# Three stacked copies per transfer instead of one, a fifth buffer of probabilities, and a new order of work

**Profile.** One profiled execution on the slowest core, in us unless ns is written; L12 is line 12 of the kernel. 1 busy time (PEld: TensorE's weight loads), 2 busy tenths in 40 slices (PEclk: granted clock), 3 DMA queues, 4 the chain that ended last, 5 costly groups with the idle time before them and its releaser, 6 DMA issues.

```text
span 168.5 us, 4294 instructions; the slowest of 8 cores (159.2 to 168.5 us)
## 1 busy us (share of the span) xinstructions
PE 142.8 (85%) x1344; PEld 107.5 (64%) x1344; DVE 106.6 (63%) x203; ACT 93.6 (56%) x158; POOL 84.0 (50%) x151
## 2 busy tenths in 40 slices
PE   5766996989890999999916999999999998999970
PEld 2345885766650655565505775666779997899960
DVE  6856959845660577989980089884304689667533
ACT  5994743464744605698700668898976531344400
POOL 6489740003240580465630086897998475125611
PEclk9999999999997555999985899999999999999996
DMA  3740212121589222224990000000000000000101
GB/s 110 200 127 31 73 43 95 47 82 64 112 302 258 89 71 81 71 71 85 99 314 7 0 4 0 4 0 6 0 4 2 4 2 0 0 4 0 62 4 62
DMA packets 9349, 10.90 MB, mean 65 GB/s; under 512 B 1776, under 2 KB 7472, under 8 KB 9328
## 3 DMA queue, kind: packets, MB, share of 16 engines
q1 hardware_dynamic: 9328, 10.63, 22.6%
HBM read 5.97 MB, written 0.52 MB: 39 GB/s over the span
## 4 chain that ended last, share of the span: by engine, by line
PE 38%; SPq 35%; issue 9%; DMA 7%; DVE 4%; ACT 3%; POOL 1%; DVEq 1%; POOLq 0%; ACTq 0%
SPq L280 32%; PE ps L325 15%; DMA stage<-w2T 7%; PE ps L466 6%; PE ps L448 5%; PE ps L532 4%; PE ps L543 3%; ACT Ks L561 2%; PE ps L420 1%; PE ps L435 1%; POOL wqkv_lo L910 1%; DVE mp L787 1%; DVE hid L866 1%; PE ps L508 1%; PE ps L479 1%
## 5 line engine op out<-in xcount | busy, mean ns | idle before, releaser
L787 DVE TENSOR_REDUCE mp<-ps 128x2 f32<-128x1024 f32 x32 | 38.3, 1221 | 22.6 <-PE ps L426 20.1
L568 ACT ACTIVATE Pt<-ps 128x1024 f32<-128x1024 f32 (+3 forms) x48 | 37.7, 815 | 13.0 <-PE ps L448 12.8
L991 POOL TENSOR_SCALAR_AFFINE_SELECT Pt<-Pt 128x256 f32<-128x256 f32 x32 | 12.9, 415 | 28.3 <-ACT Pt L568 28.0
L420 PE MATMUL ps<-Ks,Qs 64*128 64x512 f32 (+1 forms) x96 | 22.8, 479 | 4.7 <-ACT Pt L568 4.2
L448 PE MATMUL ps<-Qs,Ks 64*128 64x256 f32 (+3 forms) x192 | 21.9, 315 | 1.0 <-DVE mp L787 0.7
L466 PE MATMUL ps<-Pt,Vg 128*32 128x256 f32 (+3 forms) x384 | 22.5, 347 | 0.0
L325 PE MATMUL ps<-wqkv_hi,w_hi 128*128 128x256 f32 x128 | 22.1, 286 | 0.1
L448 PEld LDWEIGHTS ps<-Qs,Ks 64*128 64x128 f32 x192 | 15.6, 196 | 10.0 <-issue 8.7
L325 PEld LDWEIGHTS ps<-wqkv_hi,w_hi 128*128 128x128 f32 x128 | 18.1, 191 | 0.4 <-issue 0.2
L910 POOL TENSOR_TENSOR kT_lo<-hid,kT_hi 128x256 fp32r<-128x256 f32 x16 | 11.8, 743 | 12.6 <-ACT kT_hi L561 12.5
L420 PEld LDWEIGHTS ps<-Ks,Qs 64*128 64x128 f32 x96 | 10.8, 209 | 9.4 <-issue 8.6
(11 more groups left out here) (131 smaller groups left out, 286.5 us busy)
## 6 DMA issues: line engine op xcount, KB each, us to landing
Ks<-kT_hi SPq DMA_DIRECT2D x28, 64.0 KB, 2.4
stage<-x SPq DMA_DIRECT2D x4, 256.0 KB, 5.3
stage<-w1T SPq DMA_DIRECT2D x1, 1024.0 KB, 7.7
stage<-w3T SPq DMA_DIRECT2D x1, 1024.0 KB, 10.8
stage<-w2T SPq DMA_DIRECT2D x1, 1024.0 KB, 11.5
Ks<-kT_lo SPq DMA_DIRECT2D x14, 64.0 KB, 2.4
Qs<-qT_hi SPq DMA_DIRECT2D x28, 32.0 KB, 2.0
xq_s<-xq SPq DMA_DIRECT2D x1, 512.0 KB, 9.2
```

Of the source, the lines that this page charges most:

```text
L420: mm = nc.tensor.matmul(banks[:, half, at:at + w], Qs[rows, 2 * g + pp, i * P:(i + 1) * P], Ks[rows, 2 * g + pp, k0:k0 + w], start=True, s ...
L568: nc.scalar.activation(Pt[:, t % PBUF, :, 0:w].rearrange("p (a f) q -> p f a q", f=2), ring(("S", t))[:, :, 0:2 * w].rearrange("p f (a q) ...
L787: nc.vector.tensor_reduce(mp[:, 2 * pair:2 * pair + 2, slot], banks, AX.X, ALU.max, negate=True).then_inc(m_red, 1)
L991: nc.gpsimd.affine_select(out=diagonal, in_=diagonal, compare_op=ALU.is_ge, fill=0.0, base=1, pattern=[[0, HG], [2, P // 2]], channel_mult ...
```

**Timings so far.**

| | us |
|---|---|
| time, median of 3 (lowest to highest) | 171.37 (169.43 to 171.74) |
| the profiled execution's own time | 169.99 |
| its span, slowest core (core 2) | 168.5 |
| spans of the eight cores | 159.2 to 168.5 |
| TensorE busy (share of span) | 142.8 (85%) |
| VectorE, ScalarE, GpSimd busy | 106.6, 93.6, 84.0 |
| mean granted TensorE clock, core 2 | 0.931 |

**Computes.**

```
h    = LN(x);  q, k, v = h Wq^T, h Wk^T, h Wv^T        (16 heads of 16)
attn = softmax(causal(q k^T / 4)) v                     per head
x    = x + LN(attn Wo^T + bo)
h    = LN(x)
u    = silu(h W1^T) * (h W3^T)                          (hidden 1024)
out  = x + LN(fwht(u) W2^T)                             (Walsh-Hadamard, scaled by 1/32)
```

**Change tried.** Keys and queries are now kept as kT and qT with three copies side by side in the order that the stack wants, and one transfer per half, group and chunk moves all three (rows interleaved: head row d, copy r), 48 partitions at once. VectorE writes the second copy of the high part (new unit h, `high_again`). That makes 28 transfers where there were 84. The probabilities get five buffers instead of four; the split output weights (wo) live in the query buffer, so their split waits until all queries are stacked. The size of the DMA scratch area is set to 1024 bytes. ORDER is another one.

```diff
--- before.py
+++ after.py
@@ -46,7 +46,7 @@
 FIRST = [min(t for t, step in enumerate(STEPS) if step[0] == u) for u in range(len(UNITS))]
 LAST = [max(t for t, step in enumerate(STEPS) if step[0] == u) for u in range(len(UNITS))]
 BOUNDED = [t for t, step in enumerate(STEPS) if step[4]]
-PBUF = 4
+PBUF = 5
 WARM_UP = 16
 HID = 4
 DOWN = (0, 4, 6, 8)
@@ -54,18 +54,19 @@
 WEIGHTS = (1, 0, 2)
 
 ORDER = """
-f3 e0 e1 s0 s1 n0 n1 w1 B0 q0 B1 f0 f1 q1 w0 i1 e2 i0 J1-0 s2 s3 n2 J0-0 w2 I1 f2 I0 C0 P0 K0 n3 K1 P1 M0-0 M0-1 M0-2 B2 B3
-q2 q3 C1 M1-0 J1-1 X0 P2 P3 M1-1 K2 S0 M1-2 S1 J0-1 M2-0 K3 C2 X1 V0 S2 K4 K5 K6 S3 K7 M2-1 K8 M2-2 S4 V1 V2 V3 K9 S5 C3 O0
-S6 M3-0 X2 Tw13-0 V4 Tw13-1 S7 Tw13-2 M3-1 S8 V5 M3-2 S9 K10 V6 V7 K11 M4-0 S10 M4-1 V8 S11 M4-2 M4-3 K12 X3 M4-4 V9 S12
-M4-5 M4-6 C4 K13 S13 K14 O1 K15 V10 V11 S14 M5-0 K16 V12 O2 S15 M5-1 Tw13-3 X4 Tw13-4 M5-2 V13 V14 V15 S16 M5-3 O3 S17 M5-4
-S18 V16 M5-5 Tw13-5 K17 S19 M5-6 Tw13-6 V17 K18 V18 M6-0 K19 K20 K21 S20 M6-1 A0 V19 Tw13-7 S21 M6-2 Two-0 S22 V20 C5 M6-3
-M6-4 M6-5 V21 A1 H0 X5 H1 Tfly-0 M6-6 K22 W0 K23 R0-0 C6 S23 S24 M7-0 Tfly-3 S25 K24 V22 V23 Tfly-2 M7-1 S26 M7-2 R0-1 V24
-K25 S27 S28 V25 V26 S29 Z0-0 K26 K27 R0-2 M7-3 K28 K29 Tfly-1 V27 X6 K30 M7-4 S30 K31 V28 Tfly-4 V29 K32 R0-3 Tfly-5 S31 S32
-M7-5 S33 K33 K34 O4 Tfly-6 K35 V30 V31 S34 M7-6 C7 K36 S35 R0-4 V32 V33 R0-5 Z0-1 K37 K38 S36 V34 V35 S37 S38 O5 X7 V36 R0-6
...
+e0 f3 s0 e1 s1 w1 n0 f0 i1 n1 B0 q0 f1 B1 s2 q1 w0 s3 i0 J1-0 w2 h1-0 n2 e2 I1 f2 h0-0 J0-0 I0 P0 n3 C0 M0-0 P1 M0-1 M0-2 K0
+B2 q2 B3 M1-0 K1 q3 J1-1 X0 P2 h1-1 C1 P3 S0 M1-1 M1-2 S1 C2 M2-0 V0 S2 K2 M2-1 S3 K3 X1 M2-2 K4 K5 J0-1 h0-1 S4 M3-0 K6 X2
+Tw13-0 V1 M3-1 K7 V2 C3 V3 S5 M3-2 S6 K8 S7 O0 K9 S8 K10 V4 K11 V5 S9 S10 M4-0 V6 V7 Tw13-1 M4-1 X3 M4-2 V8 S11 M4-3 Tw13-2
+Tw13-3 V9 M4-4 K12 S12 M4-5 V10 S13 M4-6 C4 S14 K13 O1 V11 S15 Tw13-4 M5-0 M5-1 V12 X4 M5-2 V13 S16 K14 M5-3 O2 S17 V14 M5-4
+K15 S18 M5-5 A0 V15 S19 M5-6 Tw13-5 K16 Two-0 V16 M6-0 V17 S20 M6-1 O3 K17 V18 K18 C5 V19 S21 S22 M6-2 A1 K19 M6-3 X5 W0 K20
+K21 Tw13-6 S23 K22 K23 S24 K24 R0-0 M6-4 V20 K25 M6-5 R0-1 K26 Tw13-7 M6-6 H0 C6 Z0-0 H1 R0-2 M7-0 S25 Tfly-0 V21 V22 Tfly-3
+M7-1 V23 Tfly-2 S26 S27 V24 M7-2 S28 K27 V25 R0-3 X6 M7-3 Tfly-1 S29 V26 R0-4 S30 V27 S31 K28 R0-5 S32 K29 M7-4 V28 K30 K31
+Z0-1 V29 S33 M7-5 S34 Tfly-4 K32 O4 Tfly-5 V30 V31 K33 M7-6 C7 S35 K34 S36 Tfly-6 V32 K35 V33 S37 K36 R0-6 S38 K37 K38 O5 L0
...
 """
 
 
@@ -105,7 +106,7 @@
 
 
 def build():
-    nc = bass.Bass("TRN2", target_bir_lowering=False)
+    nc = bass.Bass("TRN2", target_bir_lowering=False, dynamic_dma_scratch_size=1024)
 
     def given(name, shape):
         return nc.dram_tensor(name, shape, F32, kind="ExternalInput").ap()
@@ -133,12 +134,11 @@
         had_s = sb("had_s", [P, P])
         stage = sb("stage", [P, 4096])
         wqkv = [sb(f"wqkv_{n}", [P, 3, KC, D], F32R) for n in ("hi", "lo")]
-        wo = [sb(f"wo_{n}", [P, KC, D], F32R) for n in ("hi", "lo")]
         wo_raw = sb("wo_raw", [P, KC, D])
         w13 = [sb(f"w13_{n}", [P, 2, KC, H], F32R) for n in ("hi", "lo")]
         xT = [sb(f"xT_{n}", [P, KC, S], F32R) for n in ("hi", "lo")]
-        kT = [sb(f"kT_{n}", [P, NC, 2, CH], F32R) for n in ("hi", "lo")]
-        qT = [sb(f"qT_{n}", [P, NC, 2, QCH], F32R) for n in ("hi", "lo")]
+        kT = sb("kT", [P, NC, 3, 2, CH], F32R)
+        qT = sb("qT", [P, NC, 3, 2, QCH], F32R)
         Ks = sb("Ks", [P, PAIRS, S], F32R)
         Qs = sb("Qs", [P, PAIRS, SQ], F32R)
         Vg = sb("Vg", [P, KB, HEADS, 2 * DH])
@@ -170,8 +170,10 @@
         sign_col = [cols_s[:, 4:5], cols_s[:, 5:6]]
         flat = [mcat[:].rearrange("p a i t -> p (a i t)")[:, 0:1].bitcast(F32), mhalf[:, 3:4]]
         w2 = [xT[h][:].rearrange("p k t -> p (k t)").rearrange("p (c d) -> p c d", c=NF) for h in range(2)]
-        aT = [qT[h][:].rearrange("p c m t -> p (c m t)").rearrange("p (k t) -> p k t", k=KC) for h in range(2)]
-        hT = [kT[h][:].rearrange("p c m t -> p (c m t)").rearrange("p (j t) -> p j t", j=NF) for h in range(2)]
+        aT = [qT[:].rearrange("p c s m t -> p (c s m t)")[:, KC * SQ * h:KC * SQ * (h + 1)].rearrange("p (k t) -> p k t", k=KC) for h in range(2)]
+        wo = [qT[:].rearrange("p c s m t -> p (c s m t)")[:, 2 * KC * SQ + KC * D * h:2 * KC * SQ + KC * D * (h + 1)].rearrange("p (k d) -> p k d", k=KC)
+              for h in range(2)]
+        hT = [kT[:].rearrange("p c s m t -> p (c s m t)")[:, NF * HQ * h:NF * HQ * (h + 1)].rearrange("p (j t) -> p j t", j=NF) for h in range(2)]
         nT = [wqkv[0][:].rearrange("p m k n -> p (m k n)")[:, KC * HQ * h:KC * HQ * (h + 1)].rearrange("p (k t) -> p k t", k=KC) for h in range(2)]
         an, x1, yn = wo_raw, xq_s, At
 
@@ -195,7 +197,7 @@
         w_hi, w_lo, wo_hi, wo_lo = sem("w_hi"), sem("w_lo"), sem("wo_hi"), sem("wo_lo")
 
         l_st, l_mv, l_ve, l_rs, l_xn, l_T, l_hi, l_lo = (sem(f"l_{n}") for n in ("st", "mv", "ve", "rs", "xn", "T", "hi", "lo"))
-        proj, proj_hi, proj_lo, v_full, v_out = sem("proj"), sem("proj_hi"), sem("proj_lo"), sem("v_full"), sem("v_out")
+        proj, proj_hi, proj_lo, proj_dup, v_full, v_out = (sem(n) for n in ("proj", "proj_hi", "proj_lo", "proj_dup", "v_full", "v_out"))
         k_in = [[sem(f"k_in{n}_{g}") for g in range(NG)] for n in range(NC)]
         q_in = [[sem(f"q_in{n}_{g}") for g in range(NG)] for n in range(NC)]
 
@@ -271,14 +273,13 @@
 
             def stack_heads(what, c, g):
 
-                raw, to, into, slots, width = ((qT, Qs, q_in, ((0, 1), (2,)), QCH), (kT, Ks, k_in, ((0, 2), (1,)), CH))[what]
-                for h in range(2):
-                    sp.wait_ge((proj_hi, proj_lo)[h], projected(what, c, 1))
-                    for slot in slots[h]:
-                        for half in range(2):
-                            row = 64 * half + 2 + DH * slot
-                            sp.dma_start(to[row:row + DH, 2 * g:2 * g + 2, width * c:width * (c + 1)].bitcast(F32),
-                                         raw[h][64 * half + g:64 * half + 64:NG, c].bitcast(F32)).then_inc(into[c][g], 16)
+                raw, to, into, width = ((qT, Qs, q_in, QCH), (kT, Ks, k_in, CH))[what]
+                sp.wait_ge(proj_dup, PROJECTIONS.index((what, c)) + 1)
+                sp.wait_ge(proj_lo, projected(what, c, 1))
+                for half in range(2):
+                    row = 64 * half + 2
+                    sp.dma_start(to[row:row + 3 * DH, 2 * g:2 * g + 2, width * c:width * (c + 1)].bitcast(F32),
+                                 raw[64 * half + g:64 * half + 64:NG, c].bitcast(F32)).then_inc(into[c][g], 16)
 
             load_x(0)
             load_x(1)
@@ -406,11 +407,11 @@
                         pe.wait_ge(i_out, 4)
                         pe.wait_ge(mask_set, 4)
                     elif half_q == 0 or g == 0:
-                        pe.wait_ge(k_in[half_q][g], 16 * 6)
-                        pe.wait_ge(q_in[half_q][g], 16 * 6)
+                        pe.wait_ge(k_in[half_q][g], 16 * 2)
+                        pe.wait_ge(q_in[half_q][g], 16 * 2)
                     else:
-                        pe.wait_ge(k_in[1][g], 16 * 6)
-                        pe.wait_ge(q_in[1][g], 16 * 6)
+                        pe.wait_ge(k_in[1][g], 16 * 2)
+                        pe.wait_ge(q_in[1][g], 16 * 2)
                 wait_for_banks(("M", u, k))
                 banks = ring(("M", u, k))
                 for pp in (0, 1) if pair is None else (pair,):
@@ -595,13 +596,16 @@
                         act.wait_ge(o_T, u)
                     copy(Ov[:, queries(half)], Vp[:, queries(half)]).then_inc(o_copy, 1)
 
+            def queries_stacked():
+                for g in range(1, NG):
+                    act.wait_ge(q_in[0][g], 16 * 2)
+                for g in range(NG):
+                    act.wait_ge(q_in[1][g], 16 * 2)
+
             def output_hi(n):
                 half, k = divmod(n, KC)
                 if n == 0:
-                    for g in range(1, NG):
-                        act.wait_ge(q_in[0][g], 16 * 6)
-                    for g in range(NG):
-                        act.wait_ge(q_in[1][g], 16 * 6)
+                    queries_stacked()
                 act.wait_ge(a_T, n + 1)
                 copy(aT[0][:, k, queries(half)], Tp[:, queries(half)]).then_inc(a_hi, 1)
 
@@ -612,9 +616,9 @@
             def hidden_hi(n, j):
                 if j == 0 and n == 0:
                     for g in range(1, NG):
-                        act.wait_ge(k_in[0][g], 16 * 6)
+                        act.wait_ge(k_in[0][g], 16 * 2)
                     for g in range(NG):
-                        act.wait_ge(k_in[1][g], 16 * 6)
+                        act.wait_ge(k_in[1][g], 16 * 2)
                 elif j == 0:
                     act.wait_ge(f_down, 2)
                 act.wait_ge(f_h, NF * n + j + 1)
@@ -640,7 +644,8 @@
                     copy(w13[0][:, m, k, cols], w13_raw[:, m, k, cols]).then_inc(w13_hi, 1)
                 elif which == "wo":
```

(42 more changed lines are left out.)

**Outcome.** Faster: a run takes 7.8% less time than it did.

The changed kernel took 158.19 us (median of four executions, 156.74 to 169.44) against 171.5 us before: a ratio of 0.922 (95% interval 0.911 to 0.933), 13.3 us by the medians. Forecast were 158 us.

A forecast was written before the change was run, and what follows sets the result against it. TensorE bounds from 96 us, before that often SyncE's one-by-one transfer issuing. Stops of 4.0 and 5.0 plus 8 us of clock give 17 at most; 13 taken off 171.4 gives 158 us, range 153.5 to 165.5.

The forecast's parts named there:

- The issue cost is per transfer: SyncE's queue: issuing costs 0.6 us per transfer, not per byte, so 56 fewer transfers take 34 us off.
- way to the slower side: Stacking: issue time grows with rows, each 48-row transfer takes three times as long, 173 us; chance of slower 0.04.
- Both stops go: TensorE's stops for late w3T (4.0 us) and w2T (5.0 us) vanish, as both loads arrive in time.
- the first 30 us change little: Start of the kernel: little changes there, one reason for expecting part of the 17 us back as other waits.
- The clock stays up: TensorE, 50 to 68 and 84 to 96 us: 10.2 us of full clock missing, 8 of it lost on work.
- first stop: TensorE stood 4.0 us after ScalarE's split of w1T and w3T waited for w3T; counted as 4.0 us of gain.
- its discount: From 17 us at most to 13, for other waits: VectorE's maxima reductions fill 60 to 88 us almost as densely.
- second stop: TensorE stood 5.0 us for w2T, needed before the Hadamard product; counted as 5.0 us of gain.
- The order and the fifth buffer: Probabilities: the fifth buffer should add under 1 us.
- Stacking ends near 43 us: SyncE's queue: with 34 us of issuing gone, stacking ends near 43 us instead of shortly before 78.
- gated by the weights' split: w2T's load: in before the Hadamard product, held by the weights' split and not by SyncE's queue.
- The copies on VectorE: Four added copies on VectorE, some 3 us, where it has room.

**Why the prediction was right, and where it was not.**

The main cause is SyncE's queue. Before, 84 stacking transfers of 0.6 us each stood ahead of, and between, the loads of the weights; merged three to one, with the order and the four buffers of before, they bring 171 us down to 160.5 (ratio 0.933). The counter-test agrees: the changed kernel with its new order and five buffers, but each stack issued as three transfers, took 170.54 us against 170.78 for the kernel before (ratio 0.998).

**The issue cost is per transfer: right.** A transfer of three times the bytes and rows was issued in 0.60 us, as a small one. The forecast's way to the slower side, an issue time that grows with the rows, didn't occur. The Trainium skill, page "DMA: Bandwidth & Descriptors", section "Issuing engines are not separate DMA queues", says that the sequencer's time to initiate a DMA is usually small relative to the DMA itself. Here it was a quarter (0.6 us against 2.4 us to landing), but the issues follow each other on one sequencer and the landings overlap, so the sum of the issues set the pace.

**Both stops go: right, but the first was worth little.** TensorE had stood 4.0 us behind ScalarE's wait for w3T and 5.0 us for w2T. After the change no wait of TensorE between 40 and 100 us exceeds 0.66 us, and with the merge alone, in the old order, the same two places show 0.5 and 0.3 us. The forecast counted both in full and said that the first 30 us change little. That last step was wrong. With the merge alone TensorE came to the first place 2.7 us later than before (53.2 against 50.6). VectorE's new copy of the first chunk's queries took 2.98 us (0.42 for the second chunk) while GpSimd was busy beside it, TensorE waited 1.4 us for what stood behind it, and on the slowest core a stretch at half clock followed.

**The clock stays up: right as an outcome, priced too high.** The granted clock was 0.62 from 50 to 68 us and 0.72 from 84 to 96 us, and is 1.00 in both after. The page "TensorE: Matmul & The Clock Gate" of the Trainium skill, section "What's actually happening", has an idle TensorE fall to half rate; the trace before agrees, 0.50 behind a stop of 4.0 us. But the forecast counted all 8 us of clock missing on work as time. In the 14.2 us behind the first stop the clock was 0.57 in the mean, so 6.1 us of full clock were missing; with the full clock the same 116 matmuls took 10.7 us, 3.5 less. Half the clock didn't double all of the work: the matmuls of the Hadamard product did take up to 764 ns against 379, but those of the maxima 750 against 464, and TensorE's busy time in the stretch differed by 4.2 us. Another 0.7 us came back as short pauses, for VectorE and ScalarE. The forecast expected most of its discount there, from VectorE's dense reductions up to 88 us; but from 68.7 us to the second stop both kernels took 16.3 us, so nothing more was lost in that stretch.

The sum of the forecast, and what came of each term with the merge alone (slowest cores, by start and end of the waits in two traces):

| | forecast, us | came, us |
|---|---|---|
| first stop | 4.0 | 0.8 |
| clock behind the first stop | 8, both together | 3.5 |
| second stop | 5.0 | 4.6 |
| clock behind the second stop | in the 8 | 2.1 |
| sum | 17, less 4 for other waits | 11.0 |

So 6 of the 17 us had to come off (3.2 at the first stop, 2.4 of the clock, 0.4 at the second stop), and the forecast took 4.

**The clock and the stops are not independent.** A further run put dummy matmuls into the two stops of the kernel before. They held the mean clock of the cores at 0.94 or above and left the time where it was (171.09 us, ratio 1.006). One core finished its work ahead of the second stop 4.0 us earlier and stood for w2T all the same: w2T was issued at 75 to 81 us and landed at 85 to 92, whenever TensorE came to it. The clock's share is only won together with the earlier load.

**The order and the fifth buffer: mis-sized.** They were given under 1 us. The merge alone takes 160.54 us and the whole change 158.19, 2.35 us less. The intervals of the two ratios (0.924 to 0.941 and 0.911 to 0.933) overlap, but the fastest core, which hardly varies, took 156.2 to 156.3 us in the executions of the one and 153.6 in those of the other, 2.6 us less. The buffer alone gives nothing (160.73 us with five in the old order), and the new order with four buffers, for which 15 value steps had to move, nothing either (161.94 us). Together they are worth 2 to 3 us. No run shows which waits the new order removes; that cause stays open.

**Stacking ends near 43 us: wrong, without effect.** The last stack goes out at 58.6 us. The forecast took issues off a dense queue, but the shorter queue runs into its producers: it waits 9.9 us for the second chunk of queries, which TensorE projects only then. Nobody needs these stacks sooner. For w2T what counts is that it goes out at 64.4 us instead of 78.2, gated by the weights' split as forecast.

**The copies on VectorE: cheap by themselves, dear where they stood.** Some 3 us were forecast, where VectorE has room. On four cores of the changed kernel the four copies took 2.2 us (two of 0.68, two of 0.42), but on the other four 4.8 to 4.9, as the copy of the first chunk's queries alone took 2.6 to 2.7. On the four with short copies another VectorE operation took 3.1 instead of 0.4 us between 17 and 22 us; in the slowest core GpSimd worked without a pause until 21.7 us. TensorE waited 1.6 to 2.4 us for VectorE on all eight. Where the copies are placed in the first 25 us therefore matters; no run moved or removed them.

So the time of 158 us was right, but in part by luck: it was made of about 11 us from the queue and 2 to 3 from the order with its buffer, not of 13 from the queue. A discount 2 us too small and a gain from the order that was given under 1 us cancelled.

**What to carry to other kernels.**

Read the queue that issues the transfers like an engine: count its issues, multiply by the time of one, and look at what stands last in it. Make fewer and larger transfers before rearranging: moving the loads to the front of the full queue gave 3% where merging gave 7%, because something else in the queue then came late. Don't take missing clock for missing time: 6.1 us of it gave back 3.5 here. Don't count a gain ahead of a late landing either, unless the landing moves too: what one removes before it turns into waiting at it. And look at what the change adds at the start: a copy of 0.4 us took 3 us there while GpSimd was busy beside it, and TensorE was 1.6 us later for it.

**What the runs showed of the hardware that was not expected.**

Short waits can cost more than their length. With the loads moved forward in the old queue, one core waited 2.2 us for a stack at 47 to 49 us and then had the half clock until 68 us; its neighbour on the same die, in the same execution and with the same program, had no wait above 0.5 us there, kept the full clock, and ended 7.7 us earlier. In the kernel before, too, the cores lay between 159.2 and 168.5 us.

The landing of one 1 MB load differed much between cores of one execution: w2T took from 6.5 to 12.3 us in the kernel before. The core with 6.5 us was the one that ended first, at 159.2 us; it had also waited only 0.5 us at the place of the first stop.

The same VectorE operation can take several times as long while GpSimd works. A copy of 128x512 elements within one buffer took 0.42 us, and 2.98 to 3.00 on every core of the run with the merge alone, where GpSimd was at work; two normalisations of 128x256 that took 0.74 us took 4.13 in the slowest core of the changed kernel. A subtraction of 128x512 that reads PSUM kept its 0.69 us beside a busy GpSimd. The runs show this as a coincidence in time on all cores; none took GpSimd's work away.
